# Inverse norms of the first pair and the third step's k rotation placed earlier in a fused attention and MLP kernel

## The edit

- Second step (s == 1): ScalarE issues the roots of the first pair before the copy of h2T_hi and the exponentials, not between the exponentials. VectorE issues the Newton step directly after h2T_lo, not after the projection and the rotation of q.
- Third step (s == 2): VectorE rotates k as soon as k is there, ahead of the gated product of the MLP. ScalarE squares k only after that rotation. TensorE waits for the squares as well as for the rotations before it writes the next q and k.
- The bounded sums are one scalar_tensor_tensor with a tensor of the constant as second operand, in place of a tensor_scalar with two immediates. The tensor is filled once.

```diff
-ZEROS, SETS = 9, 2 + 7 * DEPTH
+ZEROS, SETS = 10, 2 + 7 * DEPTH
...
+        scales = sb("scales", [P, 4 * HEADS])
...
                         wait(pe, t_ready[1], 2 * gA)
+                        wait(pe, sq_done[1], gA)
                         product(1, k_ready)
                         wait(pe, t_ready[0], 2 * gA)
+                        wait(pe, sq_done[0], gA)
                         product(0, q_ready)
...
                         wait(act, ss_done, gA)
+                        if s == 2:
+                            act.wait_ge(t_ready[1], 2 * gA + 2)
                         nc.scalar.activation(sq[:, INNER:2 * INNER], bK, ACT.Square).then_inc(sq_done[1], 1)
...
+                    if s == 1 and U0:
+                        roots(0)
                     if s == 1 and U2:
                         act.wait_ge(h2T_ready, unit - 1)
                         nc.scalar.copy(h2T_hi[:, :], bV).then_inc(h2T_evac, 1)
                     if qs:
                         exponentials(0)
-                    if s == 1 and U0:
-                        roots(0)
...
                         bank = (bQ, bK)[n]
-                        dve.wait_ge(sq_done[n], gA + 1)
+                        if s == 2 and n == 1:
+                            dve.wait_ge(k_ready, gA + 1)
+                        else:
+                            dve.wait_ge(sq_done[n], gA + 1)
...
                         dve.wait_ge(ss_done, gA + 1)
-                        nc.vector.tensor_scalar(x, x, 1e-24, SS_SCALE, ALU.max, ALU.mult).then_inc(norm_step, 1)
+                        nc.vector.scalar_tensor_tensor(x, x, 1e-24, scales[:, :], ALU.max, ALU.mult).then_inc(norm_step, 1)
...
+                    if s == 2 and U0:
+                        turned(1)
                     if s == 2 and U2 and drain < 0:
                         gated(1, bM, 3, 1)
                     if s == 3 and U2 and drain < 0:
                         gated(2, bV, 6, 3)
                     if U0:
-                        turned(1)
+                        if s != 2:
+                            turned(1)
...
                         nc.vector.tensor_tensor(h2T_lo[:, :], bV, h2T_hi[:, :].bitcast(F32), ALU.subtract).then_inc(h2T_done, 1)
+                    if s == 1 and U0:
+                        inverse_norms()
                     if s == 1 and U1 and U2:
                         projected()
...
-                    if s == 1 and U0:
-                        inverse_norms()
                     if qs:
                         dve.wait_ge(exp_done, 2 * gS_ + 2)
...
+            nc.vector.memset(scales[:, :], SS_SCALE).then_inc(zeros_set, 1)
```

## The computation

```python
h = shift_token(x)
q, k, v = split(h @ wqkv)                 # 512 columns each
q = l2norm(q) * qs                        # over the 64 numbers of a head
k = l2norm(k) * ksc                       # t / clip(norm(t), 1e-12)
q, k = rotary_xpos(q, k)
o = local_attention(q, k, v)              # softmax over 128 keys per 64 queries
x = x + o @ wo
h = layernorm(shift_token(x)) * lg + lb
a, g = split(h @ w1 + b1)
x = x + (a * gelu(g)) @ w2 + b2
```

## Baseline

| | |
|---|---|
| median of 3 runs | 1554.17 us (1552.39 to 1554.25) |
| the profiled execution | 1556.52 us, span 1554.7 us |
| busy, share of the span | TensorE 89%, ScalarE 75%, VectorE 71%, GpSimd 63% |
| one unit in the steady stretch | about 40 us |
| bounded sums (L1161), 300 to 600 us | min 181, median 182, max 1212 ns |
| logarithm and exponential of the roots (L985, L987) | 245 and 230 ns |
| the three instructions of the Newton step (L1166, L1168, L1170) | 180, 192 and 192 ns |
| the two instructions of one rotation (L1148, L1151) | 685 and 681 ns |
| addition of the projection (L1180) | 278 ns |

### One profiled run, no edit

How to read it: one execution, slowest core, us unless ns; L and a number is a source line. 1 busy time by engine, 2 the same in 40 slices (tenths; PEclk the granted TensorE clock), 3 DMA queues, 4 the chain that set the end, 5 groups by cost and what they waited for, 6 DMA issues and landing times. The chain is left out here.

```text
span 1554.7 us, 43007 instructions
## 1 busy us (share of the span) xinstructions
PE 1376.0 (89%) x15320; PEld 1124.0 (72%) x15320; DVE 1105.5 (71%) x2362; ACT 1158.7 (75%) x3590; POOL 986.8 (63%) x899
## 2 busy tenths in 40 slices
PE   3679999999999999985879779999999999999985
PEld 2558777777777777774857567777777777787774
DVE  6857777777777777766745567777777777777763
ACT  2588888888888888862445588888888888888872
POOL 2566777777777777752102467777777777777772
PEclk9799999999999999997999899999999999999998
DMA  5011111111111111100000111111111111111111
GB/s 209 21 32 29 37 34 37 37 37 37 37 38 38 37 37 37 31 18 5 1 1 1 31 32 39 38 37 37 36 31 37 37 38 38 37 37 37 31 22 61
DMA packets 89687, 56.39 MB, mean 36 GB/s; under 512 B 72720, under 2 KB 72848, under 8 KB 89488
## 3 DMA queue, kind: packets, MB, share of 16 engines
q1 hardware_dynamic: 88410, 55.16, 15.4%
q10 hardware_dynamic: 1206, 0.29, 0.1%
HBM read 7.21 MB, written 2.10 MB: 6 GB/s over the span
## 5 line engine op out<-in xcount | busy, mean ns | idle before, releaser
L1357 POOL TENSOR_TENSOR rot<-rot,rn 128x1024 f32<-128x1024 f32 x128 | 243.5, 1902 | 290.7 <-DVE rn L1170 284.0
L994 ACT ACTIVATE pr<-ps,nmax 128x128 f32<-128x128 f32 x1024 | 360.8, 378 | 14.5 <-DVE nmax L1195 14.5
L1348 POOL TENSOR_TENSOR rot<-t,rot 128x512 f32<-128x512 f32 x256 | 327.6, 1280 | 16.6 <-DVE rot L1151 16.6
L1375 POOL TENSOR_TENSOR pr<-pr,rs 128x512 f32<-128x512 f32 x256 | 261.6, 1043 | 63.9 <-DVE rs L1246 63.9
L1148 DVE TENSOR_TENSOR t<-ps,ropeL 128x512 f32<-128x512 f32 x256 | 175.3, 685 | 101.2 <-ACT sq L1001 86.4
L994 ACT ACTIVATION_READ_ACCUMULATOR pr<-ps,nmax 128x1 f32 x1024 | 223.6, 218 | 0.0
L752 PE MATMUL ps<-wqkv_hi,hT_hi 128*128 (+1 forms) x384 | 176.0, 458 | 27.3 <-DVE rot L1151 13.6
L1195 DVE TENSOR_REDUCE nmax<-ps 128x8 f32<-128x1024 f32 x128 | 156.5, 1223 | 40.4 <-PE ps L832 37.1
L1151 DVE TENSOR_TENSOR rot<-ps,ropeL 128x512 f32<-128x512 f32 x256 | 174.2, 680 | 0.0
L759 PE MATMUL ps<-ids,rot 128*128 128x128 f32 x1024 | 143.4, 279 | 33.5 <-POOL rot L1357 32.3
L759 PEld LDWEIGHTS ps<-ids,rot 128*128 128x128 f32 x1024 | 120.6, 143 | 62.1 <-POOL rot L1357 47.2
(11 more groups left out here) (172 smaller groups left out, 3042.6 us busy)
## 6 DMA issues: line engine op xcount, KB each, us to landing
Vm<-Vs SPq DMA_DIRECT2D x224, 128.0 KB, 2.3
yst<-Y SPq DMA_DIRECT2D x32, 128.0 KB
h<-Y SPq DMA_DIRECT2D x30, 128.0 KB
yst<-Y SPq DMA_DIRECT2D x32, 112.0 KB
h<-Y SPq DMA_DIRECT2D x32, 112.0 KB
out<-X SPq DMA_DIRECT2D x8, 256.0 KB, 2.0
Y<-in_wqkv SPq DMA_DIRECT2D x2, 768.0 KB, 7.1
X<-in_x SPq DMA_DIRECT2D x1, 1536.0 KB, 6.8
```

What stands on the lines that cost most here:

```text
L994: e = nc.scalar.activation(pr[:, ts % 2, b, :], bS[h][:, pair * P:(pair + 1) * P], ACT.Exp, bias=nmax[:, 4 * h + pair:4 * h + pair + 1], a ...
L1348: nc.gpsimd.tensor_tensor(rot[:, s, n, :], t1[:, n, :, :].rearrange("p h d -> p (h d)"), rot[:, s, n, :], ALU.add).then_inc(added[n], 1)
L1357: nc.gpsimd.tensor_tensor(both, both, rn[:, tn // 2, (tn % 2) * 2 * HEADS:(tn % 2 + 1) * 2 * HEADS] .unsqueeze(2).to_broadcast([P, 2 * HEA ...
L1375: nc.gpsimd.tensor_tensor(p4, p4, rs[:, 4 * b:4 * b + 4].unsqueeze(2).to_broadcast([P, 4, P]), ALU.mult).then_inc(pn_done, 1)
```

## Forecast, written ahead of the run

TensorE, busy 287.09 of 300 us, was taken as the bound; removing its waits for the scaled tile, 0.65 to 0.75 us times 28, saves 18 to 21 us, plus one at most from short sums: 1535 us, range 1524 to 1548.

## On the chip

New time over old: 1.0052, so slower.

The changed kernel took 1563.48 us (median of 5 runs, 1560.74 to 1564.19) against 1553.05 us for the kernel before (median of 5, 1549.97 to 1554.25). The ratio is 1.0052, with a 95% interval of 1.0037 to 1.0066: it is slower by half a per cent, not faster.

What follows compares the result with a forecast made beforehand.

Steps and rivals of the forecast that it cites:

- The bounded sums: 1.21 us in the unit shown and 0.18 in the median one, should stay near 0.2 us; adds one us at most.
- the early inverse norms: Second step: roots and Newton steps earlier, inverse norms about 1.3 us sooner; 0.65 to 0.75 us times 28, 18 to 21 us.
- two rotations of 0.69 and 0.68 us: Second step: work that, with a projection of 0.28 us, stood ahead of the Newton steps on VectorE in the kernel before.
- by itself it brings little: Third step: VectorE rotates k during ScalarE's gelus; VectorE was idle there, so little gain, no size given.
- My strongest way to slower: Roots delay h2T_hi's copy, Newton steps the projection, k's rotation the gated product: 28 more 0.5 us waits, 1568 us; slower: 0.06.

## Looking back

### Why the prediction was wrong

**The main cause.** The changed kernel took 1563.5 us instead of 1553.1 because the third step's k rotation, moved to the front, writes its products with the cosines into a buffer (t1) from which GpSimd is still to add the second step's k. In a unit (one sequence in one layer) of the steady stretch of the first layer VectorE idles 2.00 us for that addition, and ScalarE, told to square k only after the rotation, idles 0.65 us, which pushes the copy of qT and the scores. With nothing changed but a buffer of its own for these products the kernel took 1539.1 us, 1% less than before (ratio 0.9895, 0.9878 to 0.9911).

**What was right: the early inverse norms.** I said that TensorE's 0.95 us wait for the scaled tile in each unit would go, that not all of it would be kept because the first gelu binds next, and that 18 to 21 us would be left: 1535 us. With k's rotation put back in its old place and all the rest of the change kept, the kernel took 1537.9 us, 16.6 us less than the 1554.4 us of the kernel before beside it. TensorE's first product of the MLP behind the turned k (the hidden product) began 0.72 us sooner, near the 0.75 I had worked out. The term was a little too large because a unit kept only 0.55 us of that in the first layer and 0.37 in the second; further on the scores again wait for ScalarE's copies, which came forward only by 0.36 us. One reading was loose: what I called two rotations of 0.69 and 0.68 us are the two instructions of one rotation, that of q; the sum is the same.

**The step that failed: "by itself it brings little".** That was my price for rotating k early. I saw that VectorE was idle at the place where k's rotation was to go and took idle time for free time. I priced no wait of the new place but the one written in the diff, that for k's product. The rotation has a second one, which the diff leaves as it was: it must not overwrite t1 before GpSimd has added the second step's k. In its old place, between 300 and 600 us, this wait never ended last. All of it stood in the trace of the kernel before. GpSimd's addition ended at 415.33 us of that trace; moved up with the inverse norms by 1.2 us it would end near 414.1, while k's product was done near 412.5. The rotation takes 1.28 us (0.60 to the start of its second instruction, 0.68 for that), so the square could begin near 415.4. Before, it began at 415.09, and the earlier roots would have let it begin near 414.7. So the square, the copies of kT and qT behind it, and the scores had to come later than before, not sooner. With the early rotation put alone on the kernel before, on its late inverse norms, VectorE waited 3.17 us, ScalarE 1.66 us, and the kernel took 1606.9 us in its one run.

My strongest way to slower named several new waits of 0.5 us, among them the gated product behind k's rotation. TensorE did wait 0.24 us for that product in one such unit, but with the buffer of its own, and the same order, it did not. So I named the place but not the wait that matters, and gave everything slower 6 in 100.

**The bounded sums: wrong, for a small sum.** I said that the new form would stay near 0.2 us where the old one took 1.21. It took 1.21 to 1.23 us in the second step of each steady unit of the first layer, like the old form in the kernel before (1.21); with the old form put back the changed kernel took 1566.2 us in one run, no faster. The instruction works on 32 numbers per partition and ends within 0.1 us of the end of GpSimd's addition, so the time is a wait for that addition, not work. The Trainium skill (SBUF — State Buffer, section "Who interferes with whom") states that a VectorE instruction with two SBUF inputs contends with a GpSimd instruction that reads SBUF, and that tensor_scalar can enter a mode that contends as well; whoever is first holds the port for its whole instruction. By that rule the new form, with its second input in SBUF, escapes nothing, and the trace agrees: 1.23 us against 0.19 us with GpSimd idle. The trace also agrees that the first one holds the port where the starts are 0.016 us or more apart; nearer than that VectorE was held up in most cases although the profile has it start first. In the second layer's measured units the kernel before started the instruction 0.018 to 0.025 us ahead of GpSimd and took 0.18 us; in the changed kernel the lead was 0.011 to 0.020 us, the instruction was held up in five of eight units, and those were 0.36 us longer (40.12 against 39.76 us). With the buffer of its own, or with k rotated in its old place, units in which it was held up were no longer than the others (39.44 to 39.48 us), so being held up cost time only where k's rotation stood behind GpSimd's addition.

**A term that was missing.** TensorE's added waits for the squares were not in my sum. With all of them taken out but the one ahead of the fourth step's k product, in one run, a unit of the first layer came to 40.30 us instead of 40.43, so they cost 0.13 us there; over the 16 units of that layer I estimate 2 us.

**Why the square waits at all.** ScalarE and VectorE both read k from one PSUM bank, and the order square then rotation was turned round, not dropped. The Trainium skill (PSUM — Partial Sum Buffer, section "PSUM bank collisions raise a hardware error") states that two engines may not access one bank in the same partitions at once, reads included. No run here shows it, and a kernel with both at once wasn't tried on the chip.

### What to carry to other kernels

Before you move an instruction into an engine's idle time, list all that it waits for, also the waits that the diff doesn't touch: who still reads the buffer it overwrites, and when is that reader done in the trace? A wait that never ended last in the old place may be the one that sets the start in the new one. And ask whether the idle time cost anything: here VectorE's 3.26 us ahead of the gated product were off the path (with k in its old place 2.79 us of them were left and the kernel took 1537.9 us; with the rotation moved into them, and its own buffer, it took 1539.1), while the exchange put ScalarE's square, which is on it, behind the move.

### What the runs showed of the hardware

- A tensor_scalar and a scalar_tensor_tensor on 128 x 32 numbers in SBUF took 0.18 and 0.19 us alone and 1.21 to 1.33 us when they started up to 0.1 us behind the start of a GpSimd addition on 128 x 512. They then ended 0.04 to 0.05 us after it. Over all traces of this case a start 0.016 to 0.028 us ahead of the addition escaped each time (26 cases, one is 490.59 against 490.61 us), and one of 0.010 us or less was held up each time (18 cases). Between the two both happened: 530.34 against 530.35 us was held up, 1482.60 against 1482.61 us was not.
- An added semaphore wait whose signal had long come was not free for TensorE at the head of the first layer's loop: 0.13 to 0.15 us per unit. In the second layer's loop, with the same waits, the first product came 0.02 to 0.05 us later and the trace shows no idle time; why it differs stays open.
